# Three of four forward sums in two float32r parts, looser first gathers, and eight sums in each early mixer turn

**Profile.** One profiled execution on the slowest core, in us unless ns is written; L12 is line 12 of the kernel. 1 busy time (PEld: TensorE's weight loads), 2 busy tenths in 40 slices (PEclk: granted clock), 3 DMA queues, 4 the chain that ended last, 5 costly groups with the idle time before them and its releaser, 6 DMA issues.

```text
span 2045.5 us, 28553 instructions
## 1 busy us (share of the span) xinstructions
PE 1939.0 (95%) x8235; PEld 1333.9 (65%) x8235; DVE 1216.5 (59%) x2687; ACT 680.3 (33%) x1462; POOL 975.2 (48%) x967
## 2 busy tenths in 40 slices
PE   7999999999999999999998889999999499999998
PEld 3446544455555555555555467888888388888897
DVE  4999991068888877555887668555558711111111
ACT  2333333333333333444332222222223722222242
POOL 0000001067777777776567777777762123333332
PEclk9999999999999999999999999999997699999999
DMA  8332235466666666777455554333332754554573
GB/s 296 147 154 99 104 150 212 191 195 193 205 188 199 199 198 196 224 222 253 148 155 161 149 161 137 105 101 98 99 86 83 274 167 111 127 122 115 131 199 73
DMA packets 135876, 328.74 MB, mean 161 GB/s; under 512 B 24593, under 2 KB 66865, under 8 KB 134449
## 3 DMA queue, kind: packets, MB, share of 16 engines
q1 hardware_dynamic: 81744, 201.34, 27.0%
q0 software_dynamic: 50688, 123.79, 24.3%
q10 hardware_dynamic: 3296, 1.80, 0.3%
HBM read 198.13 MB, written 128.71 MB: 160 GB/s over the span
## 4 chain that ended last, share of the span: by engine, by line
PE 80%; DVE 8%; DMA 5%; issue 3%; ACT 2%; POOL 1%; DVEq 1%; ACTq 0%; POOLq 0%
PE bank L696 28%; PE bank L794 11%; PE bank L2057 10%; PE bank L2068 9%; PE bank L1986 4%; PE bank L1977 4%; PE bank L603 3%; DVE arena L859 2%; DMA arena<-table_bwd,arena 2%; DMA arena<-table_fwd,arena 1%; POOL arena L755 1%; PE bank L1915 1%; PE bank L790 1%; DVE arena L415 1%; PE bank L791 1%
## 5 line engine op out<-in xcount | busy, mean ns | idle before, releaser
L696 PE MATMUL bank<-arena,work 128*128 128x512 f32 x1600 | 733.4, 595 | 2.5 <-ACT arena L689 1.2
L859 DVE TENSOR_TENSOR arena<-arena,bank 128x257 f32 x880 | 369.6, 420 | 239.3 <-PE bank L794 145.3
L755 POOL DMA_INDIRECT arena<-table_fwd,arena x416 | 413.1, 993 | 143.0 <-issue 96.3
L755 POOL DMA_INDIRECT arena<-table_bwd,arena x416 | 399.9, 961 | 155.5 <-PE bank L794 84.1
L696 PEld LDWEIGHTS bank<-arena,work 128*128 128x128 f32 x1600 | 291.6, 190 | 274.8 <-issue 263.0
L794 PE MATMUL bank<-arena,onehot 128*128 x1360 | 399.4, 390 | 28.5 <-DMA arena<-table_bwd,arena 15.1
L689 ACT ACTIVATE arena<-bank 128x512 f32<-128x512 f32 x400 | 239.5, 599 | 504.8 <-PE bank L696 501.2
L794 PEld LDWEIGHTS bank<-arena,onehot 128*128 128x128 f32 x1360 | 237.6, 191 | 108.8 <-issue 86.4
L1801 ACT ACTIVATE arena<-bank,work 128x256 f32<-128x256 f32 (+1 forms) x280 | 120.8, 432 | 284.2 <-PE bank L2057 277.5
L1593 DVE TENSOR_TENSOR xn<-bank,work 128x256 f32<-128x256 f32 x56 | 23.8, 424 | 321.6 <-PE bank L2068 321.6
L1114 POOL DMA_INDIRECT out<-xn,work x56 | 89.5, 1599 | 250.1 <-DVE xn L199 183.0
(11 more groups left out here) (331 smaller groups left out, 1935.3 us busy)
## 6 DMA issues: line engine op xcount, KB each, us to landing
table_fwd<-arena SPq DMA_DIRECT2D x100, 512.0 KB, 2.7
table_bwd<-arena SPq DMA_DIRECT2D x100, 512.0 KB, 3.2
arena<-in_W SPq DMA_DIRECT2D x35, 1024.0 KB, 5.6
arena<-in_W SPq DMA_DIRECT2D x2, 4096.0 KB, 13.7
arena<-table_fwd,arena POOLq DMA_INDIRECT x416, 3.3
arena<-table_bwd,arena POOLq DMA_INDIRECT x416, 2.8
work<-x_transposed SPq DMA_DIRECT2D x50, 128.0 KB, 4.2
mix_rows<-arena SPq DMA_DIRECT2D x25, 256.0 KB, 2.6
```

The lines of the kernel that those rows point to most:

```text
L696: last = pe.matmul(ps[4 + s % 2][:, :], xT[t % 2][:, k * P:(k + 1) * P], ar(W_off[d] + k * 4096 + c * 512, 512), start=(k == 0), stop=(k = ...
L755: e.indirect_dma_start(msg[m % RING][:, 0:C], None, table[d], bass.IndirectOffsetOnAxis(ap=idx[d][:, j:j + 1], axis=0)).then_inc(s_ga[m % ...
L859: vec.tensor_tensor(to, to, ps[sum_bank(n)][:, 0:W], ALU.add).then_inc(s_ac, 1)
```

**Timings so far.**

| | us |
|---|---|
| median of 3 runs (range) | 2046.05 (2042.9 to 2049.86) |
| the profiled execution | 2047.25 |
| its span | 2045.5 |
| TensorE (PE) busy | 1939.0, 95% |
| VectorE (DVE) busy | 1216.5, 59% |
| ScalarE (ACT) busy | 680.3, 33% |
| GpSimd (POOL) busy | 975.2, 48% |
| granted TensorE clock, mean | 0.977 |

**Task.**

```python
xn = layernorm(x)                                  # 3125 rows of 256
# graph part: 53125 edges, 16 relation types, both directions
proj = einsum('ni,rio->rno', xn, W)                # Wf, then Wb
m = (proj[etypes, src_idx] + bias) * norm_per_edge[:, None]
m_dir = segment_sum(m, dst_idx, num_segments=n)    # forward; backward with src and dst exchanged
gnn = 2 * (xn @ loop_weight) + self_bias + m_forward + m_backward
# mixer: softmax over features (q) and over rows (k), linear attention, then an MLP
x = x + gnn + mixer(xn)
x = x + top2_of_8_experts(layernorm(x))            # LN, gelu MLP with hidden size 1024
```

**Patch.** Three of four forward sums of the second pass are made in two parts instead of every other one (300 instead of 200 of 400). Gathers 16 to 31 of each direction no longer wait for a sum of their own direction, but for the earlier gather on the same semaphore, and those of the second direction for the ring's place as well. In each of the first 8 of the 25 turns over the mixer's rows 8 sums are made (about 6 before), in the 17 others about 5.

```diff
@@ def gather(e, m):
             d, j = divmod(m, EC)
             if GS <= j < RING:
-                G.wait(s_sm, d * TE + j - GS + 1)
-            elif m >= RING:
-                G.wait(s_sm, last_step(m - RING) + 1)
+                e.wait_ge(s_ga[m % GS], 16 * (m // GS))
+            if m >= RING:
+                e.wait_ge(s_sm, last_step(m - RING) + 1)
@@
-        split = [n for n in range(TE - LEFT) if n % 2 == 1]
+        split = [n for n in range(TE - LEFT) if n % 4]
         rank = {n: i for i, n in enumerate(split)}
@@
         def rows_upto(t):
-            return TE - LEFT + (M1E - TE + LEFT) * t // NT
+            return TE - LEFT + 8 * min(t, 8) + (M1E - TE + LEFT - 64) * max(0, t - 8) // (NT - 8)
```

**Forecast.** VectorE was taken to bound the second pass's sorting part, and the gathers the rest of that pass. Sum: 2046 + 10 (pass) - 8 (mixer's first turns) = 2048 us, range 2033 to 2063 us.

**Effect.** Run time went up by 0.85%.

| | before | after |
|---|---|---|
| median, us (range, runs) | 2047.92 (2042.9 to 2050.31, 8) | 2065.12 (2063.02 to 2067.1, 8) |
| span of the profiled execution, us | 2045.5 | 2062.3 |
| last projection product (L696) starts at, us | 952.9 | 969.9 |
| last sorting product (L603) starts at, us | 792.8 | 812.6 |
| TensorE waits for low halves in the whole pass (L790 for L839), us | 3.2 | 23.0 |

The ratio is 1.0085, 95% interval 1.0074 to 1.0096. The whole difference is there when the second pass ends: its last product starts 17.0 us later, and the span is 16.8 us longer. Within the pass, the sorting part is 19.8 us longer (812.6 against 792.8) and the rest 2.8 us shorter (157.3 against 160.1).

A forecast was written before the change was run, and what follows sets the result against it.

The forecast's parts named there:

- The price of the split for TensorE: Second pass: a plain sum takes TensorE about 0.42 us, one in two parts 0.24; 100 more splits save 20 us.
- VectorE as the bound of the sorting part: Second pass, slots 5 to 135: added subtractions of 0.424 us exceed VectorE's slack, costing about 12 us.
- the idle time that new work can use: Second pass, 500 to 800 us: about 14 us of VectorE's waits for PE and ScalarE counted as slack.
- the forecast's own way to slower: VectorE only two sums ahead, late halves stall TensorE; with fuller turns 14 us more, 2062 us; slower overall 0.36.
- Its other half: Mixer's first turns: fuller turns add time, counted together with the stalls from late low halves as 14 us more.
- The rest of the pass: Second pass behind the sorting: VectorE has room, but gathers every 1.24 us against sums every 1.27 leave 2 us to win.
- The mixer's turns: Mixer's first turns: 65th sum in turn 9, not 11, at 7.7 us a turn frees the 33rd backward gather: -8 us.
- the relaxed gather wait: Gathers before the mixer's turns: the looser wait fills the ring but alone moves no later gather.

**Why the prediction was wrong.**

The prediction was no change, 2048 us, from two terms that cancel: 10 us lost in the second pass and 8 us won in the mixer's early turns. The time was 2065.12 us against 2047.92 us, beyond the range of 2033 to 2063 us. Both terms missed: the pass became 17.0 us longer, and the 8 us never came.

The main cause of the 17 us: VectorE has no room for more low halves (the subtraction that it makes for each sum in two parts) while the backward edges are being sorted; 71 of the 100 new ones fall there. With 100 dead subtractions of the same size put at the same places, and nothing split further, the kernel before took 2061.4 us, a ratio of 1.0068; the split of three in four alone took 2062.82 us, also 1.0068; and the split with narrower additions, which give VectorE 0.13 us back per sum, took 2047.87 us, 0.9998. So the dead subtractions alone account for 14.0 us of the 17.2 us.

**The price of the split for TensorE, right.** It was put at 0.42 us for a plain sum and 0.24 us for one in two parts; the chain after has 0.43 us and 0.12 + 0.12 us. Its busy time fell by 10 us and not by 20, but the ends of its products are modelled in the records, and a part of them ran at a lower clock.

**VectorE as the bound of the sorting part, right in kind and too small.** The forecast took 0.424 us for each additional subtraction, let VectorE first fill 14 us of idle time per 300 us that it spent waiting for other engines, and so came to 12 us for the sorting part. With the change it was 19.8 us. The term that was mis-sized is the idle time that new work can use: after the change VectorE still waits 12.4 us per 300 us for sums and high halves, where it waited 13.8 us before. A low half has to wait for its high half, and the sums come back from TensorE, which itself waits for low halves. That is the forecast's own way to slower, low halves that stall TensorE: 23.0 us of waiting for them in the whole pass instead of 3.2. Its other half, fuller turns that cost time, did not come about.

The price was off too, in the other direction: 100 subtractions add 30.7 us to VectorE's busy time, since the next instruction starts 0.34 us after one of 0.42 us has started. At that price the 71 more of the sorting part are 71 x 0.31 = 22 us, an estimate, and the measured 19.8 us is nearly all of it. The dead subtractions made the sorting part 12.9 us longer, close to the forecast's 12, but by luck: they are cheaper than 0.42 us and fill 8 us of idle time per 300 instead of 14 (the waits fell from 13.8 to 5.9 us), and the two errors cancel.

The 0.42 us from start to end is what these tensors cost in every run: a subtraction of 256 columns takes 421 to 424 ns and an addition of 129 columns 286 ns against 419 for 257, that is 1.04 ns a column and about 150 ns for the instruction. (The Trainium skill, VectorE: DVE Perf Modes, The TRN2 errata, gives (N + 151)/0.96 ns for a float32 addition of two tensors. Applied to the subtraction that is an estimate of 424 ns at 256 columns; the trace agrees with its 421 to 424 ns.)

**The rest of the pass, right.** Behind the sorting VectorE has room, and 2.8 us were won there, where 2 us were forecast; with the split alone it was 2.5 us.

**The mixer's turns, the step that failed altogether.** Eight sums a turn were to make the sum that frees the ring 8 us sooner. With the gather waits and the turns changed alone, the kernel took 2046.23 us against 2047.42 us, ratio 0.9996 with 1 within its interval. The gather in question started only 1.9 us sooner, since a turn of eight sums took 8.6 us and not 7.7: I priced the turn by VectorE's work alone, and neither TensorE (busy for 33.22 of 40 us) nor VectorE (30.73) was full there. TensorE's waits for VectorE grew from 0.6 to 7.9 us in these turns; whether they make up the missing time was not tested. That the relaxed gather wait would do nothing by itself fits the trace: GpSimd's pauses of 12.35 and 5.17 us became one of 18.63 us.

**What stays open.** In the profiled run of the whole change the granted clock was 0.93 in three stretches of 25 us of the sorting part, and 1.00 in the same stretches of the kernel before. This may hold up to 5 us of the 19.8 us, an estimate; no run separates it. The dead subtractions cost their 13.1 us in the pass with the clock at 1.00, so the main cause stands without it. Nor do the runs tell whether the whole change (1.0085) costs more than the split alone (1.0068): the intervals overlap.

Even with VectorE relieved, TensorE's saving did not shorten the pass: 225 sums in 300 us, as 228 before. The waits run in a circle there, low half for high half, high half for gather, gather for a sum a few places back, and TensorE waits 15.2 us before the split sums. That this circle, with its fixed number of sums ahead, sets the pace is read from the waits and not shown; no run with a longer ring or with both kinds of halves made earlier was done.

**What to carry to other kernels.**

An engine that waits 5% of its time for others, in pieces of a few tenths of a microsecond to 2 us, does not have 5% to give: of 14 us in 300, work that waits for nobody used 8, and work that itself waits for another engine used 1.4. Before moving work from the busiest engine to the next, add the same amount of dead work to the receiver alone. Here that run gave 14.0 us of the 17.2 us; it prices the move without any of its gain, and without the waits that real work brings along. Price an added instruction by how much the engine's busy time grows, not by its own length, where the records overlap. A relaxed wait only helps if the next wait behind it doesn't inherit the pause.

**What the runs showed that was not expected.**

- Low halves made four sums ahead instead of two made it 10 us worse (2073.0 us against 2062.82 with the split alone). What is done earlier pushes back something else, here the additions and one-hot matrices that TensorE waits for (8.5 and 8.4 us in 300), and VectorE then waited 15.7 us for high halves instead of 5.4.
- The split was worth nothing to TensorE in either setting: it costs the same with its saving (1.0068) as the bare subtractions without it (1.0068), and with VectorE relieved it gives nothing back (0.9998 against 0.9991 without the split).
- Halving the columns of an addition gave only 32% of its time back (419 to 286 ns).
- With the whole change the granted clock fell to 0.93 in three stretches of 25 us, each time in a part of the pass where it had been 1.00; with the dead subtractions, which left TensorE as busy as in the kernel before (1941.8 us against 1939.0), it did not.
